# The last of a tile's six rounds of sums over h moves from GpSimd to VectorE

### Which function is being tuned?

```python
def oct_ternary_linear(xp, W):
    Wq = ternary_dequant(W)                       # scale * {-1, 0, 1}
    M = jnp.einsum('jik,jod->koid', S_OCT, Wq)    # S_OCT: the octonion signs, 8x8x8
    return jnp.einsum('...id,koid->...ko', xp, M)

y = jnp.einsum('bct,bcd->bdt', x, cond_weights[cond])        # x: 32 x 64 x 1024, float32
gate = oct_ternary_linear(y as 8 blocks of 128, w_gate)      # hidden size 2732
up = oct_ternary_linear(y as 8 blocks of 128, w_up)
h = silu(gate) * up
out = x + oct_ternary_linear(h as 8 blocks, w_down)
```

### What was edited?

The sixth round (k = 5) of every tile is computed by DVE. It writes its pairs into `pu_sb`, a buffer that joins the former `p_sb` and `u_sb`, and its sums over the four blocks of `h_f` that it has just read. DVE runs it right after the last chunk's low half of h. Behind it DVE's order changes: the two remaining low halves of z come first and the next tile's `y_lo` second, where `y_lo` came first. POOL runs five rounds per tile.

```diff
-        p_sb = sb("p_sb", [P, 2, TOK], F32)
-        u_sb = sb("u_sb", [P, 2, TOK], F32)
+        pu_sb = sb("pu_sb", [P, 2, 2, TOK], F32)
+        p_sb, u_sb = pu_sb[:, 0], pu_sb[:, 1]
...
+        z_dve = h_f[:, NC - 4:NC, 1, :]
+
+        def z_of(k):
+            return z_dve if k == NR - 1 else z_f[:]
+
-        def pair_up(add, k):
+        def pair_up(add, k, pairs):
...
-                n = NR * T + k
+                n = (NR - 1) * T + k
...
-                if n > 0:
-                    pool.wait_ge(z_lo_ready, n)
+                if k > 0:
+                    pool.wait_ge(z_lo_ready, NR * T + k)
+                elif T > 0:
+                    pool.wait_ge(z_lo_ready, NR * T)
...
-                for k in range(2, NR):
+                for k in range(2, NR - 1):
                     round_of_z(T, k)
...
-                    act.wait_ge(pairs_ready, NR * (T - 1) + 2 * (c // 4) + 2)
+                    act.wait_ge(pairs_ready, (NR - 1) * (T - 1) + min(2 * (c // 4) + 2, NR - 1))
+                    if c == NC - 4:
+                        act.wait_ge(z_lo_ready, NR * T)
...
+            def last_round_of_z(T):
+                dve.wait_ge(h_copied, NC * (T + 1))
+                dve.wait_ge(h_ready, NC * (T + 1))
+                pair_up(signed_add, NR - 1, pu_sb).then_inc(pairs_ready_dve, 1)
+                dve.wait_ge(pairs_ready_dve, T + 1)
+                signed_add(z_dve[:, 0:2], pu_sb[:, 0], pu_sb[:, 1], 1)
+                signed_add(z_dve[:, 2:4], pu_sb[:, 0], pu_sb[:, 1], -1).then_inc(z_ready_dve, 1)
...
                 h_lo(T, NC - 1)
+                last_round_of_z(T)
+                for k in range(len(Z_LO_AFTER), NR):
+                    z_lo(T, k)
                 if T + 1 < NT:
                     y_lo(T + 1)
-                for k in range(len(Z_LO_AFTER), NR):
-                    z_lo(T, k)
                 for s in range(SUB):
                     add_down(T, s)
```

More of the change, by code:

```diff
@@ L376, in build @@
         z_ready = sem("z_ready")
+        pairs_ready_dve = sem("pairs_ready_dve")
+        z_ready_dve = sem("z_ready_dve")
         z_hi_ready = sem("z_hi_ready")
@@ L397, in pair_up @@
                     n = a.stop - a.start
-                    op = add(h_pairs[:, a, r0, :], h_f[:, c:c + 2 * n - 1:2, v, :],
+                    op = add(pairs[:, a, r0, :], h_f[:, c:c + 2 * n - 1:2, v, :],
                              h_f[:, c + 1:c + 2 * n:2, v, :], sign)
@@ L524, in round_of_z @@
                     pool.wait_ge(z_ready, n)
-                pair_up(signed_add, k).then_inc(pairs_ready, 1)
+                pair_up(signed_add, k, h_pairs).then_inc(pairs_ready, 1)
                 pool.wait_ge(pairs_ready, n + 1)
-                if n > 0:
-                    pool.wait_ge(z_lo_ready, n)
+                if k > 0:
+                    pool.wait_ge(z_lo_ready, NR * T + k)
+                elif T > 0:
+                    pool.wait_ge(z_lo_ready, NR * T)
                 signed_add(z_f[:, 0:2], h_pairs[:, 0], h_pairs[:, 1], 1)
@@ L592, in split_h @@
                 if T > 0 and c % 4 == 0:
-                    act.wait_ge(pairs_ready, NR * (T - 1) + 2 * (c // 4) + 2)
+                    act.wait_ge(pairs_ready, (NR - 1) * (T - 1) + min(2 * (c // 4) + 2, NR - 1))
+                    if c == NC - 4:
+                        act.wait_ge(z_lo_ready, NR * T)
                 act.activation(h_f[:, c], bank_r(s, 0), ACT.Copy).then_inc(h_copied, 1)
             def z_hi(T, k):
-                n = NR * T + k
-                act.wait_ge(z_ready, n + 1)
+                if k == NR - 1:
+                    act.wait_ge(z_ready_dve, T + 1)
+                else:
+                    act.wait_ge(z_ready, (NR - 1) * T + k + 1)
                 if T == 0 and k == 0:
@@ L605, in z_hi @@
                     act.wait_ge(down_c_ready, len(corr))
-                act.activation(z_op[:, k, 0], z_f[:], ACT.Copy).then_inc(z_hi_ready, 1)
+                act.activation(z_op[:, k, 0], z_of(k), ACT.Copy).then_inc(z_hi_ready, 1)
             def chunk(T, c):
@@ L779, in z_lo @@
                 dve.wait_ge(z_hi_ready, NR * T + k + 1)
-                dve.tensor_tensor(z_op[:, k, 1], z_f[:], z_op[:, k, 0], ALU.subtract).then_inc(z_lo_ready, 1)
+                dve.tensor_tensor(z_op[:, k, 1], z_of(k), z_op[:, k, 0], ALU.subtract).then_inc(z_lo_ready, 1)
+            def last_round_of_z(T):
[5 more added lines that the diff above has]
+                signed_add(z_dve[:, 2:4], pu_sb[:, 0], pu_sb[:, 1], -1).then_inc(z_ready_dve, 1)
             def add_p(dst, bank, m, K):
@@ L795, in chunk @@
                     dve.wait_ge(u_ready, n)
-                signed_add(p_sb[:], bank_pr(s), q_sb[:], G2[K // 2] if K % 2 else 1).then_inc(p_ready, 1)
+                if T > 0 and c == 0:
+                    dve.wait_ge(z_ready_dve, T)
+                signed_add(p_sb, bank_pr(s), q_sb[:], G2[K // 2] if K % 2 else 1).then_inc(p_ready, 1)
                 if c > 0:
```

### Where does the old version spend its time?

One profiled execution on the slowest core, in us unless ns is written; L12 is line 12 of the kernel. 1 busy time (PEld: TensorE's weight loads), 2 busy tenths in 40 slices (PEclk: granted clock), 3 DMA queues, 4 the chain that ended last, 5 costly groups with the idle time before them and its releaser, 6 DMA issues.

```text
span 766.4 us, 16879 instructions
## 1 busy us (share of the span) xinstructions
PE 692.2 (90%) x6934; PEld 624.8 (82%) x6934; DVE 519.6 (68%) x830; ACT 336.3 (44%) x529; POOL 422.2 (55%) x448
## 2 busy tenths in 40 slices
PE   4259959899998999899998999899998999989994
PEld 3248948799897999789897999789897998988893
DVE  2859648566875678566875678566884668567846
ACT  4434746144452555245452554335451545334531
POOL 0200996664766356664766456764666347864560
PEclk9569989999999999999999999999999999999998
DMA  8200010031000210021000310021100300011001
GB/s 247 107 1 20 38 59 3 2 110 58 3 2 28 84 59 1 2 91 62 19 2 2 111 59 2 1 85 32 56 1 2 110 2 1 2 59 53 1 2 56
DMA packets 16703, 31.32 MB, mean 41 GB/s; under 512 B 3314, under 2 KB 10482, under 8 KB 16626
## 3 DMA queue, kind: packets, MB, share of 16 engines
q1 hardware_dynamic: 16626, 30.24, 11.9%
HBM read 21.84 MB, written 8.39 MB: 39 GB/s over the span
## 4 chain that ended last, share of the span: by engine, by line
PE 60%; POOL 19%; issue 9%; DVE 5%; ACT 5%; SPq 1%; DMA 0%; DVEq 0%; POOLq 0%
PE ps L918 49%; POOL z_f L505 8%; POOL h_pairs L505 8%; PE ps L995 7%; PE ps L905 3%; DVE z_op L780 2%; ACT z_op L606 2%; POOL down_u L505 2%; POOL z_op L505 1%; ACT h_op L591 1%; PE ps L912 1%; DVE o_sb L421 1%; POOL y_f L505 1%; ACT h_f L594 1%; DVE u_sb L785 1%
## 5 line engine op out<-in xcount | busy, mean ns | idle before, releaser
L918 PE MATMUL ps<-y_op,gate_table 128*128 128x256 f16 x2112 | 273.5, 275 | 13.7 <-DVE h_op L775 8.7
L918 PE MATMUL ps<-y_op,up_table 128*128 128x256 f16 x2112 | 271.9, 274 | 2.7 <-DVE up_table L718 2.7
L918 PEld LDWEIGHTS ps<-y_op,gate_table 128*128 128x128 f16 x2112 | 208.1, 99 | 39.8 <-DVE h_op L775 9.2
L918 PEld LDWEIGHTS ps<-y_op,up_table 128*128 128x128 f16 x2112 | 207.5, 98 | 28.1 <-DVE up_table L718 3.2
L505 POOL TENSOR_TENSOR h_pairs<-h_f 128x256 f32<-128x256 f32 x144 | 149.9, 1069 | 104.1 <-ACT h_f L594 100.3
L505 POOL TENSOR_TENSOR z_f<-h_pairs 128x512 f32<-128x512 f32 x96 | 129.7, 1372 | 99.2 <-DVE z_op L780 96.6
L618 ACT ACTIVATE ps<-ps,small 128x512 f32<-128x512 f32 x96 | 63.6, 662 | 164.3 <-DVE ps L785 122.8
L780 DVE TENSOR_TENSOR z_op<-z_f,z_op 128x1024 f16<-128x1024 f32 x48 | 61.8, 1288 | 86.9 <-ACT z_op L606 86.9
L995 PE MATMUL ps<-down_u,z_op 128*128 128x256 f16 x768 | 97.1, 285 | 19.6 <-DVE z_op L780 19.6
L421 POOL TENSOR_TENSOR o_sb<-o_sb,wd_sb 128x256 f32<-128x256 f32 (+1 forms) x140 | 81.6, 620 | 51.8 <-DVE wd_sb L830 50.7
L995 PEld LDWEIGHTS ps<-down_u,z_op 128*128 128x128 f16 x768 | 76.6, 102 | 31.9 <-DVE z_op L780 20.8
(11 more groups left out here) (72 smaller groups left out, 438.9 us busy)
## 6 DMA issues: line engine op xcount, KB each, us to landing
x_in<-in_x_dram SPq DMA_DIRECT2D x8, 1024.0 KB, 5.1
o_sb<-in_x_dram SPq DMA_DIRECT2D x16, 512.0 KB, 3.7
out_dram<-o_sb SPq DMA_DIRECT2D x16, 512.0 KB, 2.7
h_op<-in_L_ffn_w_gate_dram SPq DMA_DIRECT2D x3, 512.0 KB, 5.5
h_op<-in_L_ffn_w_up_dram SPq DMA_DIRECT2D x3, 512.0 KB, 5.5
z_op<-in_L_ffn_w_down_dram SPq DMA_DIRECT2D x1, 1364.0 KB, 9.2
cond_bd<-in_L_cond_weights_dram SPq DMA_DIRECT2D x32, 16.0 KB, 2.9
idx_sb<-in_itok_B_dram SPq DMA_DIRECT2D x1, 0.1 KB
```

Source lines behind the costliest of these rows:

```text
L918: mm = pe.matmul(dst, table[m][:, slot, q, :], y_op[:, op, e, :], start=(i == 0 and e == 0), stop=(i == len(terms) - 1 and e == 1))
```

### What were the times without the change?

| | before |
|---|---|
| median of 3 runs | 768.2 us (767.93 to 768.47) |
| the profiled execution: its time, and its span | 768.18 us, 766.4 us |
| PE busy | 692.2 us, 90% |
| DVE busy | 519.6 us, 68% |
| POOL busy | 422.2 us, 55% |
| ACT busy | 336.3 us, 44% |
| POOL `h_pairs<-h_f`, 128x256 and 128x512 | x144, 149.9 us, mean 1069 ns |
| POOL `z_f<-h_pairs`, 128x512 | x96, 129.7 us, mean 1372 ns |
| DVE `p_sb<-ps,q_sb`, 128x512 float32 | x96, 65.9 us, mean 686 ns |
| DVE `z_op<-z_f,z_op` (`z_lo`), 128x1024 | x48, 61.8 us, mean 1288 ns |

### Faster or slower?

Run time went down by 3.6%.

The changed kernel takes 740.89 us (median, 740.41 to 741.57 in four runs); the kernel before takes 768.34 us beside it (767.93 to 768.62). The ratio is 0.9644, with a 95% interval of 0.9627 to 0.9661.

The account below looks back on a forecast made before the run. The prediction took TensorE to bound the kernel; removing its 19.6 us wait and three low clocks of 1.66 us saves 24.6 us, giving 743.6 us, stated as 744 for small waits elsewhere, range 740 to 750.

Parts of the forecast that it names:

- The wait for z would vanish: At seven tile ends, TensorE's wait for the last z, 2.8 us each, 19.6 us in all, goes; z complete near 490.
- Work would leave a serial chain: Behind the last h of a tile, POOL's sixth-round work, about 6.2 us, leaves the chain to the last z.
- DVE's four adds at 0.69 us each, 2.8 us: DVE does the sixth round in four operations of about 0.69 us, from 480.2 to 483, beside POOL's fifth round.
- `y_lo` slowed POOL: At a tile's end, DVE's y_lo beside POOL's fifth round slows it; without y_lo it should end near 486.5, not 488.20.
- The clock: three low tile ends at 1.66 us: After the gap at some tile ends TensorE's clock is 0.66, losing 1.66 us; three such losses should vanish.
- The sum: the wait of 19.6 us and three low clocks, 24.6 us less, 744 us: Whole kernel: 19.6 us plus three times 1.66 us saved, giving 743.6 us, stated as 744.
- small waits elsewhere: Anywhere in the changed kernel, small new waits may come up, so 743.6 us was stated as 744.
- The other side: `y_lo` so late that the next tile waits: Next tile's start: y_lo over 8 us later than reckoned, 1 us a tile lost, 775 us; slower given 0.03.

### Why was the prediction right?

The kernel is bound by TensorE, and at the end of seven of its eight tiles TensorE stood idle for the last of the sums over h. The main cause of the gain is that this wait is gone: 2.97 us from matmul to matmul at each of seven tile ends, 20.8 us, and with it a low clock behind four of them, 6.7 us; the spans differ by 27.4 us. The change has two halves, the sixth round on DVE and the new order of DVE's work. With the sixth round moved to DVE but the old order kept, the kernel took 740.43 us, as fast as with both halves of the change (740.89 us): the move alone is enough.

**The wait for z would vanish.** It did. The profile had 19.6 us of it before and none after. The forecast had z complete near four microseconds before TensorE asks; it is complete 3.8 us before.

**Work would leave a serial chain.** Right. Before, POOL's fifth round, its sixth, a high half and a low half ran one behind the other, 17.3 us in a tile (479.40 to 496.72). Now the sixth round runs on DVE beside POOL's fifth, which starts at 464.27 in the same tile of the trace after, and z is complete at 474.92: 10.7 us, forecast 10.6.

**DVE's four adds at 0.69 us each, 2.8 us.** Mis-sized: they took 4.1 us (464.99 to 469.09). The two engines took turns. DVE's first add, begun just before one of POOL's, took 0.68 us; its next three took 1.10 to 1.22 us each, and POOL's add took 1.24 us, where it takes 0.73 with nothing beside it:

```profile
464.99 0.68 DVE L707 TENSOR_TENSOR pu_sb<-h_f 128x512 f32<-128x512 f32 x1
465.03 1.24 POOL L514 TENSOR_TENSOR h_pairs<-h_f 128x256 f32<-128x256 f32 x1
```

POOL's fifth round ended when forecast, 7.2 us after its start (7.1 forecast). That is in part luck: the forecast had it faster because `y_lo` no longer runs beside it and named no price for DVE's adds there. With nothing beside it the round takes 5.4 us, so the adds cost it 1.7 us. The longer adds cost the kernel nothing, since DVE then waits for POOL anyway; with three of the four left out the stretch from the first to the last matmul on z stayed at 597.8 us against 597.9.

**`y_lo` slowed POOL.** Right, and worth more than the forecast made of it. With POOL's six rounds kept and only the order changed, the pairs of the fifth round took 2.85 us instead of 4.83 and its sums 2.49 instead of 3.89. The 3.4 us so won exceed the wait of 2.8 us, and the kernel took 751.37 us. That is 17 of the 27 us from a change of order. The rest stayed away as TensorE then idled 1.4 us at the start of each of seven tiles (1.6 us from matmul to matmul, 11 us in all), when `y_lo` and, by the times, `add_down` behind it came late. The last tile of the kernel before had shown it: it has no next tile and no `y_lo`, POOL's pairs took 2.85 us in it, and TensorE had no wait.

```profile
737.08 2.85 POOL L505 TENSOR_TENSOR h_pairs<-h_f 128x256 f32<-128x256 f32 x4 [2.14 <-ACT h_f L594]
...
740.01 2.49 POOL L505 TENSOR_TENSOR z_f<-h_pairs 128x512 f32<-128x512 f32 x2
...
751.50 3.66 PE L995 MATMUL ps<-down_u,z_op 128*128 128x256 f16 x32
```

The forecast noted the missing wait without asking for its reason. The gains of the two halves don't add up (27.9 and 17.0 us alone, 27.5 together), since both remove the same wait.

The Trainium skill, page "SBUF — State Buffer", section "Who interferes with whom", says that a DVE instruction with two SBUF inputs contends with a GpSimd instruction that reads SBUF. By that rule the trace agrees: `y_lo`, DVE's adds of the sixth round and POOL's adds all read two tensors from SBUF, and both sides got longer (`y_lo` alone 4.20 us, beside POOL 5.38; POOL's pairs alone 2.85 us, beside `y_lo` 4.83).

**The clock: three low tile ends at 1.66 us.** The mechanism was right, the count one short. Granted clock of TensorE around such a wait in the kernel before (stretch, its length, PE busy, clock, DMA share, GB/s):

```profile
485.00:493.90 8.90, 8.90 (x131) 1.00 0.01 2
493.90:496.70 2.80, 0.07 (x2) 1.00 0.00 0
496.70:497.70 1.00, 0.92 (x7) 0.79 0.00 0
497.70:498.70 1.00, 1.00 (x7) 0.50 0.06 16
...
499.70:500.70 1.00, 1.00 (x7) 0.50 0.00 0
500.70:501.70 1.00, 1.00 (x11) 1.00 0.00 0
```

Busy throughout up to 493.9, then idle for 2.8 us at clock 1.00 (2.4 GHz), and only after work has begun again does the clock drop to 0.50 (1.2 GHz). The matmuls of all seven tile ends that had the wait:

```profile
148.40:153.40 5.00, 5.00 (x31) 3.86 (x32) 3.81 (x6) 0.69 (x1) 0.00 (x0) 0.66 0.01 3
236.40:239.90 3.50, 3.50 (x33) 3.13 (x34) 3.35 (x6) 0.69 (x1) 0.00 (x0) 1.00 0.00 0
322.60:327.60 5.00, 5.00 (x31) 3.86 (x32) 3.73 (x6) 0.69 (x1) 0.00 (x0) 0.66 0.00 0
410.60:414.00 3.40, 3.40 (x32) 3.05 (x33) 3.25 (x6) 0.69 (x1) 0.00 (x0) 1.00 0.00 0
496.80:501.80 5.00, 5.00 (x31) 3.84 (x32) 3.61 (x6) 0.69 (x1) 0.00 (x0) 0.66 0.01 3
584.80:589.80 5.00, 5.00 (x32) 3.77 (x33) 3.90 (x6) 0.69 (x1) 0.35 (x1) 0.66 0.01 3
672.70:676.20 3.50, 3.50 (x33) 3.13 (x34) 3.35 (x6) 0.69 (x1) 0.00 (x0) 1.00 0.00 0
```

The last column but two is the clock, behind the busy times of PE, its weight loads, DVE, ACT and POOL: 0.66 as the mean in four stretches, 1.00 in three, after waits equal to within 0.02 us. Four times 1.66 us are 6.6 us; the forecast had counted two among four ends and put down three, while the trace before has all seven. After the change the same place shows 1.00:

```profile
474.90:478.60 3.70, 3.70 (x67) 3.68 (x65) 3.70 (x4) 0.00 (x0) 0.00 (x0) 1.00 0.00 0
478.70:482.20 3.50, 3.50 (x36) 3.14 (x34) 3.50 (x6) 0.69 (x1) 0.00 (x0) 1.00 0.02 5
```

**The sum: the wait of 19.6 us and three low clocks, 24.6 us less, 744 us.** 3.1 us too slow. Against the measured 740.89 us, the fourth low clock makes 1.7 us; taking the wait as 2.8 us of idle time, when it is 2.97 from matmul to matmul, makes 1.2 us over seven tiles; and 0.4 us were added for small waits elsewhere that didn't come. The kernel before, 0.1 us slower beside the changed one than when the forecast was made, takes 0.1 us off again.

**The other side: `y_lo` so late that the next tile waits.** It didn't come here. `y_lo` ended 14.8 us after POOL's fifth round began (479.04), and its first two pieces earlier, so the next tile's matmuls at 482.17 found it ready. It had been reckoned 16.1 us, at its slowed duration of 5.38 us; behind z nothing of POOL's runs beside it, and it took 4.21 us. With the order alone changed and POOL's six rounds kept, this delay did come, at 1.4 us a tile.

### What carries over to other kernels?

When the critical engine waits for the end of a chain across engines, look at which instructions run beside the chain, not only at those in it: here a `y_lo` that nobody waited for yet stretched POOL's part by 3.4 us, more than the wait. Compare the same place in an iteration that lacks the neighbour (the last tile) before moving work. Two remedies for one wait don't add up, and a late job moved behind the chain drags what follows it: with the order alone changed, a new wait of 1.4 us came up at the next tile's start.

### What did the runs show of the hardware?

GpSimd's and VectorE's adds with two inputs in SBUF slowed each other, and over a series of them both lost. In the changed kernel four VectorE adds on 128x512 float32 took 4.1 us beside GpSimd, 0.68 us the first and 1.10 to 1.22 us each of the others; where the three others were left out, the single add, begun just before one of GpSimd's, took 0.68 us. GpSimd's four adds on 128x256 took 4.27 us beside the four, 3.36 us beside the single one, where only the add that overlapped it was long (1.24 us), and 2.85 us with none.

A wait of TensorE of 2.8 us was followed by the 1.2 GHz clock in four of seven cases, and one of 1.4 us, in the kernel with the order alone changed, in none of seven: there the granted clock has a mean of 1.00 in every stretch of about 100 us from 125 to 740 us. The Trainium skill, page "TensorE: Matmul & The Clock Gate", section "What's actually happening", tells of a monitor that sets the clock by how busy TensorE has been lately. The traces agree in that, from 125 us on, the clock fell only behind idle time, and nothing here tells why equal waits ended differently.
